# Soft alignment in three blocks of rows instead of five, with its DMA groups apart from the blocks

## The chip, the core and the metric

The kernel runs on one core of a Trainium2 chip. The metric is the device time of one execution in microseconds. Before the change three runs were timed; their median counts.

## What is computed

Two sets of 32 token sequences of 128 tokens each go through three layers:

```python
h = tok_ref(x, y, W_embed, W_proj, b_proj, W_gap, b_gap)      # soft alignment, gradient
h = h + attn_ref(layernorm(h), Wq, Wk, Wv, Wm)                # 8 heads
h = h + ffn_ref(layernorm(h), Wg, W, V, W2)                   # 8 experts, the best 2 of each token
```

The change touches the first layer alone. There `theta = zx @ zy^T` is the 128 x 128 matrix of match scores of each pair, and the result is the gradient of the alignment value with respect to `theta`:

```python
V[i, j] = theta[i-1, j-1] + logsumexp(V[i-1, j-1], V[i-1, j] + A, V[i, j-1] + A)
aln = grad(V[128, 128], theta)
```

This gradient is the posterior probability of each cell: a sum over paths from the upper left, times a sum over paths from the lower right, over the total.

## The kernel before, in words

**The alignment.** 32 pairs in two directions (forward, and backward on the reversed matrix) make 64 lanes, and each row of the matrix is cut in a left and a right half of H = 64 columns, which makes 128 partitions. The right half runs SKEW = 2 rows behind the left one, so 128 rows take STEPS = 130 steps. A step s does the following for one row, on four engines:

- VectorE: `best_from_above` (L1371) takes the maximum over the diagonal and upper neighbour, from the row above in the tile M; `best_of_row` (L1392) scans along the row and gives the best score (the gauge) in M.
- POOL: `gauge(s)` (L1205) adds the cost of the cell and writes row s % RING of the tile N; `differences(s)` (L1213) subtracts N from the neighbours in M and writes the tile C3. POOL's order is gauge(s), then differences(s - 1).
- ScalarE (ACT): `coefficients` (L964, L965) takes exponentials of C3 into one of six PSUM banks; `to_right_half` (L977) copies the last column of the left half to the first one of the right half; `copy_rows` (L972) copies six to twelve finished rows of sums from XP to X, from where they are stored.
- VectorE again: `weigh` (L1380) multiplies the sums of the row above with two of the exponentials, `sum_of_row` (L1402) scans along the row of sums XP. These two run LAG = 4 rows behind the gauge, in one program order: in iteration k of a block VectorE issues L1371 for row k, L1380 for row k - 4, L1392 for row k, L1402 for row k - 4.

The sums are linear numbers that grow by large factors, so the 130 steps are cut into BLKS = 5 blocks of ROWS = 26. A block has ROWS + LAG iterations: the first four have no sums, the last four have no gauge. Between two blocks VectorE splits each sum in exponent and mantissa, sets the mantissa back to X0 = 2^-60, and adds the logarithm of the exponent to the gauge (L1428, L1431, L1432, L1435). The new block starts from these.

**The queue of SyncE (SP).** It works in program order. First the costs: `store_costs` (L517, L518) writes 26 rows of the scores to DRAM, SP waits for it to land, and `load_costs` (L527) brings them back in the order of lanes with four DMAs; so five times, for the five blocks (the first in two pieces, rows 0 to 10 ahead, by ACT's queue). VectorE waits for the group's costs at the first row of each block. Then, for each of the first four blocks, SP waits for POOL's gauge and for ACT's copies of its 26 rows and `store_rows` (L490, L492) sends them to DRAM with eight DMAs. The last block goes in four parts (LAST: rows 0 to 11, 12 to 18, 19 to 23, 24 and 25 of it), its sums in part on ACT's queue. Between the parts SP waits for the store of the fourth block and loads rows 0 to 101 of the first four pairs (L567, L568). At the end it waits for all stores and loads the rest (L577, L580).

**The ring of N.** RING = 3 * ROWS = 78 rows. At the first row of block 3 POOL waits until block 0 has been stored, at block 4 until block 1 has.

**Behind the alignment.** `log_posterior` (L1460) adds both directions' gauges and the negative total, ACT takes the exponential, and `posterior` (L1468, L1470) multiplies the sums of both directions, 1 / X0 and that exponential. This happens for eight groups of four pairs, each ahead of its attention. Attention and experts follow, with matmuls on TensorE (L859 and L869 are the experts').

Of the kernel before, what the change touches and what calls it, by code (L numbers as in the profile page):

```python
# [5 lines left out]
def tower(nc, tok_x, tok_y, we_t, w_proj, b_proj, w_gap, b_gap, iota66, wqk_pl, wv_bd, w_m, w_g, w_up, v_up, w_down,  # L6
# [9 lines left out]
    H = T // 2  # L16
    ROWS = 26
    BLKS = 5
    STEPS = ROWS * BLKS
# [3 lines left out]
    PITCH = ROWS + 2  # L23
    RT = BLKS * PITCH
    RING = 3 * ROWS
    NEG = -100000000.0
    X0 = 2.0 ** -60
    LN2 = 0.6931471805599453
    LNX0 = 60.0 * LN2
    EXPONENT, MANTISSA, ONE = 0x7F800000, 0x007FFFFF, 1 << 23  # L30
    X0_BITS = (127 - 60) * ONE

    ctx = ExitStack()
    with ctx:
# [96 lines left out]
        free = D[:, at - (RING + 4 * ROWS) * H:at]  # L131
# [116 lines left out]
        s_th = [sem(f"s_th{c}") for c in range(BLKS)]  # L248
# [12 lines left out]
        s_lst = [sem(f"s_lst{c}") for c in range(BLKS)]  # L261
# [8 lines left out]
        s_thw = [sem(f"s_thw{c}") for c in range(BLKS)]  # L270
# [121 lines left out]
        def edge_rows(e):  # L392

            of_m = e + 1 if e + 1 < ROWS else None
            of_x = e - LAG if 1 <= e - LAG < ROWS else None
            return of_m, of_x

        m_edge, x_edge, edges = {}, {}, 0
        for i in range(BLKS):
# [3 lines left out]
            for e in range(ROWS + LAG):  # L403
                edges += 1
                of_m, of_x = edge_rows(e)
# [72 lines left out]
        def store_rows(eng, c, first, end, gauge=True, linear=True, last=False):  # L478

            for h in range(2):  # L480
                lo, hi = span(c, h)
                lo, hi = max(lo, c * ROWS + first), min(hi, c * ROWS + end)
                if lo >= hi:
                    continue
                at = slot_of(c, lo - c * ROWS + 1)
# [10 lines left out]
        LAST = (0, 12, 19, ROWS - SKEW, ROWS)  # L496
        PARTS = [(0, 7, 13, 20, ROWS)] * (BLKS - 1) + [LAST]

        def copied(i, rows):

            return 4 * i + sum(a < rows for a in PARTS[i][:-1])
        stored = [128] * (BLKS - 1) + [32 * sum(max(span(BLKS - 1, h)[0], (BLKS - 1) * ROWS + a)
                                                < min(span(BLKS - 1, h)[1], (BLKS - 1) * ROWS + b)
                                                for a, b in zip(LAST, LAST[1:]) for h in range(2))]

        @block.sync
        def _(sp):
# [13 lines left out]
            def load_costs(c, first):  # L521
                for h in range(2):
                    lo, hi = span(c, h)
                    lo = max(lo, c * ROWS + first)
# [17 lines left out]
            for c in range(BLKS - 1):  # L542
                sp.wait_ge(s_gauge, ROWS * (c + 1))
                sp.wait_ge(s_copied, copied(c, ROWS))
                store_rows(sp, c, 0, ROWS)
            def gauge_rows(first, end):

                sp.wait_ge(s_gauge, STEPS - ROWS + end)
                store_rows(sp, BLKS - 1, first, end, linear=False, last=True)

            def linear_rows(first, end):

                sp.wait_ge(s_copied, copied(BLKS - 1, end))
                store_rows(sp, BLKS - 1, first, end, gauge=False)

            DONE = (BLKS - 1) * ROWS - SKEW
# [8 lines left out]
            sp.wait_ge(s_lst[BLKS - 2], stored[BLKS - 2])  # L565
# [357 lines left out]
        def _(act):  # L923
# [55 lines left out]
            def to_right_half(i, e):  # L979

                of_m, of_x = edge_rows(e)
                if of_m is not None:
                    act.wait_ge(s_row, i * ROWS + of_m)
                    m, m_to = M[0:64, slot_of(i, of_m), H:H + 1], M[64:128, slot_of(i, of_m + SKEW), 0:1]
                if of_x is not None:
                    act.wait_ge(s_lin, i * ROWS + of_x)
# [8 lines left out]
            for i in range(BLKS):  # L995
# [866 lines left out]
```

## Time and profile before

| what | us |
|---|---|
| median of the runs | 621.96 |
| lowest and highest of the three | 618.74, 622.23 |
| span of the profiled execution | 642.8 |
| VectorE (DVE) busy in that span | 448.4 |
| ACT busy | 394.3 |
| TensorE (PE) matmuls busy | 373.1 |
| POOL busy | 303.5 |

The profiled execution is a run of its own. Its time is known as the span alone, from its first instruction to its last; what lies around the span is not in the page. In the rows below, times are in microseconds from the start of the span, a duration follows the start, L and a number is a line of the kernel, and what stands in brackets at the end of a line is the idle time of the engine before it and what ended it.

### The profile page before, as it was taken

Reading aid. Unit: us, or ns where it says so; the run is one execution under the profiler, and the core shown is the slowest. Engines: PE = TensorE matmul, PEld = TensorE weight load, DVE = VectorE, ACT = ScalarE, POOL = GpSimd, SP = SyncE. Lnnn points to the kernel's source line nnn. Section 1 sums busy time; section 2 is a strip of 40 time slices with the busy share of each in tenths; the row PEclk is TensorE's granted clock in tenths of the full one; section 3 lists DMA queues with packets and bytes.
Section 4 is the critical chain, followed back from the end, with each engine's and each line's share of the span. In section 5 each row is a group of like instructions: output and inputs, shape, how many; then the busy total and the mean of one; then the engine's idle time right before and its main releaser. Section 6 shows DMA issues by size and latency. Waiting matters only on the chain.

```text
span 642.8 us, 14076 instructions
## 1 busy us (share of the span) xinstructions
PE 373.1 (58%) x3595; PEld 326.1 (51%) x3595; DVE 448.4 (70%) x1539; ACT 394.3 (61%) x1176; POOL 303.5 (47%) x478
## 2 busy tenths in 40 slices
PE   3300000000004787877797767998888789999990
PEld 2200000000002565665566557887887789988990
DVE  4499999999957679899977745667656234343662
ACT  3266666665724888898888925556544446555650
POOL 1097979797923112132365440343454545444331
PEclk9999999999999988888888879899999989999996
DMA  5279855141664333352010010111222221214544
GB/s 113 48 143 179 150 109 106 21 87 35 150 153 130 101 116 116 113 150 73 18 35 27 30 47 14 34 48 43 52 59 64 72 58 56 59 53 117 150 131 114
DMA packets 113292, 54.26 MB, mean 84 GB/s; under 512 B 57102, under 2 KB 108942, under 8 KB 113061
## 3 DMA queue, kind: packets, MB, share of 16 engines
q1 hardware_dynamic: 103758, 43.49, 29.0%
q0 software_dynamic: 4320, 8.47, 4.0%
q10 hardware_dynamic: 5136, 1.41, 1.0%
q8 instruction: 31, 0.51, 0.3%
q14 instruction: 47, 0.38, 0.2%
HBM read 29.61 MB, written 24.19 MB: 84 GB/s over the span
## 4 chain that ended last, share of the span: by engine, by line
PE 34%; DVE 27%; issue 12%; ACT 10%; POOL 5%; DMA 5%; another core or an unknown queue 2%; SPq 1%; ACTq 1%; DVEq 1%; POOLq 0%
PE ps L859 18%; PE ps L869 7%; DVE D L1392 5%; POOL D L1213 3%; ACT sq L1071 3%; DVE D L1380 3%; DVE D L1402 2%; DVE ps L1371 2%; PE ps L781 2%; DMA D<-in_tok_x 2%; DVE mn L1525 2%; POOL D L1205 1%; PE ps L791 1%; PE ps L787 1%
## 5 line engine op out<-in xcount | busy, mean ns | idle before, releaser
L859 PE MATMUL ps<-xcol,wspace 128*128 128x128 f32 x1136 | 144.1, 281 | 20.5 <-ACT xcol L1103 15.9
L859 PEld LDWEIGHTS ps<-xcol,wspace 128*128 128x128 f32 x1136 | 134.7, 194 | 25.0 <-ACT xcol L1103 19.0
L1732 DVE TENSOR_TENSOR sq<-sq,ps 128x512 f32<-128x512 f32 x71 | 48.8, 687 | 86.9 <-PE ps L859 43.5
L1253 POOL DMA_INDIRECT xd_dram<-pay,slot x64 | 62.5, 977 | 94.2 <-ACT sq L1109 66.6
L1292 POOL DMA_INDIRECT y_dram<-ybuf,dest x71 | 69.9, 984 | 74.3 <-ACT ybuf L1117 49.5
L1213 POOL TENSOR_TENSOR D<-D 128x256 f32<-128x256 f32 x130 | 95.0, 733 | 0.0
L731 PE MATMUL ps<-zdiag,ones_f 32*128 32x32 f32 x2 | 0.6, 405 | 160.9 <-DVE zdiag L1448 160.9
L731 PEld LDWEIGHTS ps<-zdiag,ones_f 32*128 32x128 f32 x2 | 0.5, 304 | 161.2 <-DVE zdiag L1448 161.2
L1071 ACT ACTIVATE sq<-sq,mn 128x128 f32<-128x128 f32 x256 | 78.0, 393 | 0.0
L869 PE MATMUL ps<-wdn,sq 128*128 x568 | 77.0, 280 | 1.7 <-ACT ybuf L1117 1.6
L1109 ACT ACTIVATE sq<-ps 128x512 f32<-128x512 f32 x71 | 42.3, 596 | 52.6 <-PE ps L859 52.5
L869 PEld LDWEIGHTS ps<-wdn,sq 128*128 128x128 f32 x568 | 70.2, 195 | 2.5 <-issue 2.3
L977 ACT ACTIVATE D<-D 64x2 f32<-64x2 f32 (+1 forms) x154 | 31.1, 202 | 53.4 <-DVE D L1392 42.3
L1205 POOL TENSOR_TENSOR D<-D 128x64 f32<-128x64 f32 x130 | 39.9, 307 | 47.1 <-DVE D L1392 46.3
L781 PE MATMUL ps<-eye_sb,sq 128*128 128x128 f32 x256 | 42.9, 322 | 32.5 <-DVE pt L1531 19.2
L1402 DVE TENSOR_TENSOR_SCAN D<-ps,D 128x128 f32<-128x128 f32 x130 | 59.4, 457 | 1.1 <-DVE D L1380 0.3
L781 PEld LDWEIGHTS ps<-eye_sb,sq 128*128 128x128 f32 x256 | 34.6, 166 | 45.9 <-issue 37.3
L1117 ACT ACTIVATE ybuf<-ps,rowgate 128x128 f32<-128x128 f32 x71 | 26.0, 366 | 41.8 <-PE ps L869 33.4
L1392 DVE TENSOR_TENSOR_SCAN D<-ps,D 128x64 f32<-128x64 f32 x130 | 44.2, 340 | 8.4 <-DMA D<-th_dram 7.7
L1525 DVE TENSOR_REDUCE mn<-sq 128x8 f32<-128x1024 f32 x32 | 38.8, 1212 | 13.9 <-ACT sq L1064 11.1
L1126 ACT ACTIVATE wspace<-wspace 128x512 f32 x71 | 44.7, 630 | 3.7 <-PE ps L859 0.7
L1749 DVE COPY wspace<-wspace 128x512 f32 x71 | 31.1, 438 | 20.6 <-issue 9.2
(223 smaller groups left out, 816.1 us busy)
## 6 DMA issues: line engine op xcount, KB each, us to landing
stage<-xd_dram SPq DMA_DIRECT2D x71, 65.0 KB
D<-th_dram SPq DMA_DIRECT2D x14, 208.0 KB, 5.0
g_dram<-D SPq DMA_DIRECT2D x14, 208.0 KB, 4.6
x_dram<-D SPq DMA_DIRECT2D x14, 208.0 KB, 4.7
wspace<-in_w_up SPq DMA_DIRECT2D x8, 256.0 KB, 3.9
wspace<-in_v_up SPq DMA_DIRECT2D x8, 256.0 KB, 4.8
wdn<-in_w_down SPq DMA_DIRECT2D x8, 256.0 KB, 5.1
out<-thf SPq DMA_DIRECT2D x8, 256.0 KB
```

Of the source, the lines that this page charges most:

```text
L781: last = nc.tensor.transpose(ps[:, 5 + h // 4, T * (h % 4):T * (h % 4) + T], sq[n % 3][:, T * h:T * h + T], eye_sb[:])
L859: m = nc.tensor.matmul(ps[:, 3 + half, T * n:T * n + T], w[:, T * n:T * n + T], xcol[c % 2], start=True, stop=True)
L869: m = nc.tensor.matmul(ps[:, 7, 0:E], hid[c % 2][:, T * n:T * n + T], wdn[:, bass.ds(e, 1), n, :].rearrange("p e n -> p (e n)"), start=(n ...
L1071: m = nc.scalar.activation(v, v, ACT.Exp, bias=mn[:, n % 3, h:h + 1], scale=-1.0)
L1205: pool.tensor_tensor(N[:, s % RING, :], cells(M, slot_of(i, k + 1), 1, H + 1), TH[:, s, :], ALU.add).then_inc(s_gauge, 1)
L1213: pool.tensor_tensor(C3[:, k, :, :].rearrange("p (r d) c -> p r d c", d=2), bass.AP(tensor=m.tensor, offset=m.offset, ap=[m.ap[0], [H + 1, ...
L1253: pool.indirect_dma_start(xd_dram, bass.IndirectOffsetOnAxis(slot[:, q, j, k:k + 1], 0), pay[q % 3][:, k, j, :], None).then_inc(s_sc[2 * k ...
L1292: pool.indirect_dma_start(y_dram, bass.IndirectOffsetOnAxis(dest[:, w:w + 1], 0), yrow[w], None, bounds_check=2 * NB * T - 1, oob_is_err=F ...
L1392: nc.vector.tensor_tensor_scan(row(M, at), above(k), TH[:, s, :], cells(M, at, 0, 1), ALU.max, ALU.subtract).then_inc(s_row, 1)
L1402: nc.vector.tensor_tensor_scan(XP[:, k + 1, 2:PAIRS], weights_of(s)[:, 2, :], U[:, k % 2, :], linear(k + 1, 0), ALU.mult, ALU.add).then_in ...
L1525: V_.tensor_reduce(mn[:, n % 3, :], sq[n % 3][:].rearrange("p (h s) -> p h s", s=T), AX.X, ALU.min).then_inc(s_mn, 1)
L1732: V_.tensor_tensor(hid[c % 2], act_up[c % 2], ps[:, 4, :], ALU.mult).then_inc(s_hid, 1)
```

## The change

Blocks and DMA groups get separate lists. BLOCKS = (0, 43, 87, 130) cuts the steps into three blocks of 43, 44 and 43 rows; GROUPS = (0, 26, 43, 65, 87, 104, 130) cuts costs and stores into six groups. The tiles M and X hold 3 x 46 rows instead of 5 x 28, XP holds 46 instead of 28. N becomes a ring of 65 rows, C3 a ring of 16 instead of 26 rows. At rows 65, 87 and 104 POOL waits for the stores of those groups whose rows of N it is about to overwrite (group 0; groups 0 and 1; groups 1 and 2). ACT's copies follow one list, CUTS. VectorE waits for costs at the first row of each group. SP waits for the stores of all five earlier groups ahead of its first loads (L567, L568) instead of for one there and for all later. X0 becomes 2^-50, and the factor 1 / X0 goes from the product of the sums into the constant that is added to the gauges (LNX0), so that L1468 multiplies two tensors and no constant.

```diff
     H = T // 2
-    ROWS = 26
-    BLKS = 5
-    STEPS = ROWS * BLKS
+    GROUPS = (0, 26, 43, 65, 87, 104, 130)
+    NG = len(GROUPS) - 1
+    STEPS = GROUPS[-1]
+    BLOCKS = (0, 43, 87, 130)
+    BLKS = len(BLOCKS) - 1
     SKEW = 2
     FIRST = 11
     LAG = 4
-    PITCH = ROWS + 2
+    PITCH = max(b - a for a, b in zip(BLOCKS, BLOCKS[1:])) + 2
     RT = BLKS * PITCH
-    RING = 3 * ROWS
+    RING = GROUPS[3]
+    CR = 16
     NEG = -100000000.0
-    X0 = 2.0 ** -60
+    X0_EXP = 50
+    X0 = 2.0 ** -X0_EXP
+    PRODUCT_EXP = 2 * X0_EXP
     LN2 = 0.6931471805599453
-    LNX0 = 60.0 * LN2
+    LNX0 = PRODUCT_EXP * LN2
     EXPONENT, MANTISSA, ONE = 0x7F800000, 0x007FFFFF, 1 << 23
-    X0_BITS = (127 - 60) * ONE
+    X0_BITS = (127 - X0_EXP) * ONE
...
 
         PAIRS = 2 * (H + 1)
-        D = al("D", [128, 4 * H + 2 * RT * (H + 1) + PITCH * PAIRS + (STEPS + RING + 4 * ROWS) * H])
+        D = al("D", [128, 4 * H + 2 * RT * (H + 1) + PITCH * PAIRS + (STEPS + RING + 4 * CR) * H])
         at, parts = 0, []
-        for shape in ((2, 2 * H), (RT, H + 1), (RT, H + 1), (PITCH, PAIRS), (STEPS, H), (RING, H), (ROWS, 4, H)):
+        for shape in ((2, 2 * H), (RT, H + 1), (RT, H + 1), (PITCH, PAIRS), (STEPS, H), (RING, H), (CR, 4, H)):
             size = 1
...
 
             return i * PITCH + r
 
+        def slot_after(s):
+
+            i = max(i for i in range(BLKS) if BLOCKS[i] <= s)
+            return slot_of(i, s - BLOCKS[i] + 1)
+
+        def rows_of(i):
+
+            return BLOCKS[i + 1] - BLOCKS[i]
+
         def above(k):
 
...
                                       X[lanes, at:at + hi - lo, 1:H + 1]).then_inc(s_lst[c], 16)
 
         CHUNKS = 2 * NX
-        LAST = (0, 12, 19, ROWS - SKEW, ROWS)
-        PARTS = [(0, 7, 13, 20, ROWS)] * (BLKS - 1) + [LAST]
-
-        def copied(i, rows):
-
-            return 4 * i + sum(a < rows for a in PARTS[i][:-1])
-        stored = [128] * (BLKS - 1) + [32 * sum(max(span(BLKS - 1, h)[0], (BLKS - 1) * ROWS + a)
-                                                < min(span(BLKS - 1, h)[1], (BLKS - 1) * ROWS + b)
-                                                for a, b in zip(LAST, LAST[1:]) for h in range(2))]
+        LAST = (0, 12, 19, STEPS - GROUPS[-2] - SKEW, STEPS - GROUPS[-2])
+        CUTS = (0, 7, 13, 20, 26, 32, 38, 43, 51, 58, 65, 73, 80, 87, 93, 99, 104, 116, 123, 128, 130)
+
+        def copied(end):
+
+            return CUTS.index(end)
+        stored = [128] * (NG - 1) + [32 * sum(max(span(NG - 1, h)[0], GROUPS[-2] + a)
+                                              < min(span(NG - 1, h)[1], GROUPS[-2] + b)
+                                              for a, b in zip(LAST, LAST[1:]) for h in range(2))]
 
...
                 load_costs(c, 0)
 
-            for c in range(BLKS - 1):
-                sp.wait_ge(s_gauge, ROWS * (c + 1))
-                sp.wait_ge(s_copied, copied(c, ROWS))
-                store_rows(sp, c, 0, ROWS)
+            for c in range(NG - 1):
+                sp.wait_ge(s_gauge, GROUPS[c + 1])
+                sp.wait_ge(s_copied, copied(GROUPS[c + 1]))
+                store_rows(sp, c, 0, GROUPS[c + 1] - GROUPS[c])
+
             def gauge_rows(first, end):
 
-                sp.wait_ge(s_gauge, STEPS - ROWS + end)
-                store_rows(sp, BLKS - 1, first, end, linear=False, last=True)
+                sp.wait_ge(s_gauge, GROUPS[-2] + end)
+                store_rows(sp, NG - 1, first, end, linear=False, last=True)
 
             def linear_rows(first, end):
 
-                sp.wait_ge(s_copied, copied(BLKS - 1, end))
-                store_rows(sp, BLKS - 1, first, end, gauge=False)
-
-            DONE = (BLKS - 1) * ROWS - SKEW
+                sp.wait_ge(s_copied, copied(GROUPS[-2] + end))
+                store_rows(sp, NG - 1, first, end, gauge=False)
+
+            DONE = GROUPS[-2] - SKEW
 
             def rows_of_first(dst, src, d, done):
 
...
             gauge_rows(LAST[0], LAST[1])
             linear_rows(LAST[0], LAST[1])
-            sp.wait_ge(s_lst[BLKS - 2], stored[BLKS - 2])
+            for c in range(NG - 1):
+                sp.wait_ge(s_lst[c], stored[c])
             for d, gauge, linear in ((0, h0q[0], xf), (1, gb[0], xb)):
                 sp.dma_start(*rows_of_first(gauge, g_dram, d, True)).then_inc(s_ldq[0], 16)
                 sp.dma_start(*rows_of_first(linear, x_dram, d, True)).then_inc(s_ldx, 16)
             linear_rows(LAST[1], LAST[2])
             gauge_rows(LAST[2], LAST[3])
             gauge_rows(LAST[3], LAST[4])
-            for c in range(BLKS - 1):
-                sp.wait_ge(s_lst[c], stored[c])
-            sp.wait_ge(s_glst, stored[BLKS - 1])
+            sp.wait_ge(s_glst, stored[NG - 1])
             for d, gauge in ((0, h0q[0]), (1, gb[0])):
                 sp.dma_start(*rows_of_first(gauge, g_dram, d, False)).then_inc(s_ldq[0], 16)
-            sp.wait_ge(s_lst[BLKS - 1], stored[BLKS - 1])
+            sp.wait_ge(s_lst[NG - 1], stored[NG - 1])
...
-                nc.scalar.activation(w[:, 0, ::2], C3[:, k, 0, :], ACT.Exp, bias=n2a[:, 0:1]).then_inc(s_coef, 1)
-                nc.scalar.activation(w[:, 1:3, ::2], C3[:, k, 1:3, :], ACT.Exp).then_inc(s_coef, 1)
-
-            def copy_rows(i, end):
-
-                first = max(a for a in PARTS[i] if a < end)
-                act.wait_ge(s_lin, i * ROWS + end)
-                at = slot_of(i, first + 1)
-                nc.scalar.activation(X[:, at:at + end - first, 1:H + 1], XP[:, first + 1:end + 1, 3::2],
+                nc.scalar.activation(w[:, 0, ::2], C3[:, s % CR, 0, :], ACT.Exp, bias=n2a[:, 0:1]).then_inc(s_coef, 1)
+                nc.scalar.activation(w[:, 1:3, ::2], C3[:, s % CR, 1:3, :], ACT.Exp).then_inc(s_coef, 1)
+
+            def copy_rows(end):
+
+                first = CUTS[copied(end) - 1]
+                act.wait_ge(s_lin, end)
+                at, row = slot_after(first), slot_after(first) % PITCH
+                nc.scalar.activation(X[:, at:at + end - first, 1:H + 1], XP[:, row:row + end - first, 3::2],
                                      ACT.Copy).then_inc(s_copied, 1)
...
-                        copy_rows(i, e - LAG)
-                    if i == BLKS - 1 and e - LAG == LAST[3]:
-                        act.wait_ge(s_copied, copied(i, LAST[3]))
-                        store_rows(act, i, LAST[2], LAST[3], gauge=False)
-            copy_rows(BLKS - 1, ROWS)
-            act.wait_ge(s_copied, copied(BLKS - 1, ROWS))
-            store_rows(act, BLKS - 1, LAST[3], LAST[4], gauge=False)
+                        copy_rows(BLOCKS[i])
+                    summed = BLOCKS[i] + e - LAG
+                    if BLOCKS[i] < summed < BLOCKS[i + 1] and summed in CUTS:
+                        copy_rows(summed)
+                    if summed == GROUPS[-2] + LAST[3]:
+                        act.wait_ge(s_copied, copied(summed))
+                        store_rows(act, NG - 1, LAST[2], LAST[3], gauge=False)
+            copy_rows(STEPS)
+            act.wait_ge(s_copied, copied(STEPS))
+            store_rows(act, NG - 1, LAST[3], LAST[4], gauge=False)
             act.wait_ge(s_zm, 2)
-            nc.scalar.activation(lz[64:96, :], xz[64:96, :], ACT.Ln, scale=2.0 ** 60).then_inc(s_zl, 1)
...
             def gauge(s):
 
-                i, k = s // ROWS, s % ROWS
                 pool.wait_ge(s_row, s + 1)
-                if k == 0 and i > 2:
-                    pool.wait_ge(s_lst[i - 3], stored[i - 3])
-                pool.tensor_tensor(N[:, s % RING, :], cells(M, slot_of(i, k + 1), 1, H + 1), TH[:, s, :],
+                if s in GROUPS:
+                    for c in range(NG):
+                        if s >= RING and s < GROUPS[c + 1] + RING and GROUPS[c] + RING < GROUPS[GROUPS.index(s) + 1]:
+                            pool.wait_ge(s_lst[c], stored[c])
+                pool.tensor_tensor(N[:, s % RING, :], cells(M, slot_after(s), 1, H + 1), TH[:, s, :],
                                    ALU.add).then_inc(s_gauge, 1)
 
             def differences(s):
 
-                i, k = s // ROWS, s % ROWS
-                m, n = M[:, slot_of(i, k), 0:H], N[:, s % RING, :]
+                m, n = M[:, slot_after(s) - 1, 0:H], N[:, s % RING, :]
                 pool.wait_ge(s_gauge, s + 1)
...
 
                 def best_of_row(k):
-                    s, at = i * ROWS + k, slot_of(i, k + 1)
+                    s, at = BLOCKS[i] + k, slot_of(i, k + 1)
                     dve.wait_ge(s_above, s + 1)
                     if (i, k + 1) in m_edge:
                         dve.wait_ge(s_edge, m_edge[i, k + 1])
                     if s == 0:
                         dve.wait_ge(s_first, 64)
...
+                    s = BLOCKS[i] + k
                     dve.wait_ge(s_weigh, s + 1)
                     if (i, k + 1) in x_edge:
                         dve.wait_ge(s_edge, x_edge[i, k + 1])
-                    if i > 0 and k in PARTS[i - 1]:
-                        dve.wait_ge(s_copied, copied(i - 1, k + 1))
+                    if i > 0 and k == 0:
+                        dve.wait_ge(s_copied, copied(BLOCKS[i]) - 1)
...
 
                 h = h0q[q % 2]
                 dve.wait_ge(s_ldx, 32 * (q + 2))
-                link(V_.scalar_tensor_tensor(xf[:], xf[:], 1.0 / X0, xb[:, :, ::-1], ALU.mult, ALU.mult))
+                link(V_.tensor_tensor(xf[:], xf[:], xb[:, :, ::-1], ALU.mult))
                 dve.wait_ge(s_half, q + 1)
                 V_.tensor_tensor(h[:], xf[:], h[:], ALU.mult).then_inc(s_h0, 1)
 
```

## Rows read from the trace of the kernel before

**Rows 1.** The page's first line.
```profile
span 642.8 us, 14076 instructions
```

**Rows 2.** Groups of instructions, 30.7 to 181 us: busy us, mean ns; idle before, releasers.
```profile
L1213 POOL TENSOR_TENSOR D<-D 128x256 f32<-128x256 f32 x130 | 95.0, 733 | 0.0
L1402 DVE TENSOR_TENSOR_SCAN D<-ps,D 128x128 f32<-128x128 f32 x130 | 59.4, 457 | 1.1 <-DVE D L1380 0.3
L1392 DVE TENSOR_TENSOR_SCAN D<-ps,D 128x64 f32<-128x64 f32 x130 | 44.2, 340 | 8.4 <-DMA D<-th_dram 7.7
```

**Rows 3.** Time line of VectorE across the first block boundary: start, duration.
```profile
55.33 0.34 DVE L1392 TENSOR_TENSOR_SCAN D<-ps,D 128x64 f32<-128x64 f32 x1
...
59.45 0.20 DVE L1428 TENSOR_SCALAR ye<-D 128x66 int32<-128x66 int32 x1
...
60.57 0.35 DVE L1392 TENSOR_TENSOR_SCAN D<-ps,D 128x64 f32<-128x64 f32 x1
...
65.09 0.34 DVE L1392 TENSOR_TENSOR_SCAN D<-ps,D 128x64 f32<-128x64 f32 x1
...
66.10 0.34 DVE L1392 TENSOR_TENSOR_SCAN D<-ps,D 128x64 f32<-128x64 f32 x1
```

**Rows 4.** Line 1435: ns shortest/median/longest, first and last start.
```profile
L1435 DVE TENSOR_TENSOR D<-D,te x4: 227/228/228, 59.9 to 151.1; 128x66 f32<-128x66 f32 x4
```

**Rows 5.** SP's time line at the end, and its longest wait there (100 to 192 us).
```profile
169.34 1.89 SPq L492 DMA_DIRECT2D x_dram<-D  x4
...
180.63 3.07 SPq L490 DMA_DIRECT2D g_dram<-D  x6
```
```profile
SPq L492 <- ACT D L972: 0.7, 1, 0.7
```

**Rows 6.** Chain of waits behind the last stores, and VectorE's first instruction after it.
```profile
183.26 1.51 DMA g_dram<-D
...
184.80 0.03 SPq L575
```
```profile
187.16 1.30 DVE L1460 SCALAR_TENSOR_TENSOR h0q<-h0q,nvt,gb 128x128 f32<-128x128 f32 x4 [2.55 <-DMA gb<-g_dram]
```

**Rows 7.** SP's time line from costs to stores; its waits; time to landing (77 to 88).
```profile
37.76 0.58 SPq L517 DMA_DIRECT2D th_dram<-thf  x1
...
67.13 1.27 SPq L517 DMA_DIRECT2D th_dram<-thf  x1
...
77.60 1.67 SPq L490 DMA_DIRECT2D g_dram<-D  x1
...
86.42 1.24 SPq L492 DMA_DIRECT2D x_dram<-D  x1
```
```profile
SPq L527 <- DMA th_dram<-thr: 20.1, 5, 4.3
```
```profile
x_dram<-D SPq DMA_DIRECT2D x2, 192.0 KB, 4.4
```

**Rows 8.** Lines 1468 and 1470: ns shortest/median/longest, first and last start.
```profile
L1468 DVE SCALAR_TENSOR_TENSOR xf<-xf,xb x8: 679/684/686, 188.4 to 301.1; 128x512 f32<-128x512 f32 x8
```
```profile
L1470 DVE TENSOR_TENSOR h0q<-xf,h0q x8: 693/837/2270, 189.2 to 301.8; 128x512 f32<-128x512 f32 x8
```

**Rows 9.** Time lines of VectorE and POOL in a steady row and in a long one.
```profile
66.74 0.26 DVE L1371 SCALAR_TENSOR_TENSOR ps<-D,n2a 128x64 f32<-128x64 f32 x1
...
76.87 0.79 DVE L1371 SCALAR_TENSOR_TENSOR ps<-D,n2a 128x64 f32<-128x64 f32 x1
```
```profile
66.80 0.72 POOL L1213 TENSOR_TENSOR D<-D 128x256 f32<-128x256 f32 x1
...
76.87 0.70 POOL L1213 TENSOR_TENSOR D<-D 128x256 f32<-128x256 f32 x1
```

**Rows 10.** Two stretches: PE, PEld, DVE, ACT, POOL busy (count), granted clock, DMA share, GB/s.
```profile
181.00:240.00 59.00, 33.13 (x268) 22.43 (x269) 39.26 (x119) 36.70 (x98) 14.43 (x22) 0.97 0.42 124
240.00:300.00 60.00, 45.54 (x543) 34.55 (x546) 55.48 (x172) 51.77 (x141) 14.16 (x21) 0.86 0.42 121
```

More of the change, by code:

```diff
@@ L130, in tower @@
         U, M, X, XP, TH, N, C3 = parts
-        free = D[:, at - (RING + 4 * ROWS) * H:at]
+        free = D[:, at - (RING + 4 * CR) * H:at]
         tokx = TH[0:V3, SKEW:SKEW + NB * T // H, :].rearrange("p a c -> p (a c)").bitcast(i32)
@@ L247, in tower @@
         s_thr = sem("s_thr")
-        s_th = [sem(f"s_th{c}") for c in range(BLKS)]
+        s_th = [sem(f"s_th{c}") for c in range(NG)]
         s_gap = sem("s_gap")
@@ L260, in tower @@
         s_ren = sem("s_ren")
-        s_lst = [sem(f"s_lst{c}") for c in range(BLKS)]
+        s_lst = [sem(f"s_lst{c}") for c in range(NG)]
         s_glst = sem("s_glst")
@@ L269, in tower @@
         s_tokx = [sem(f"s_tokx{k}") for k in range(2)]
-        s_thw = [sem(f"s_thw{c}") for c in range(BLKS)]
+        s_thw = [sem(f"s_thw{c}") for c in range(NG)]
         s_qkh = sem("s_qkh")
@@ L390, in beside, with edge_rows @@
                            ap=[a.ap[0], [b.offset - a.offset, 2]] + [list(x) for x in a.ap[1:]])
-        def edge_rows(e):
-            of_m = e + 1 if e + 1 < ROWS else None
-            of_x = e - LAG if 1 <= e - LAG < ROWS else None
+        def edge_rows(i, e):
+            of_m = e + 1 if e + 1 < rows_of(i) else None
+            of_x = e - LAG if 1 <= e - LAG < rows_of(i) else None
             return of_m, of_x
@@ L402, in tower @@
                 m_edge[i, 2] = x_edge[i, 2] = edges
-            for e in range(ROWS + LAG):
+            for e in range(rows_of(i) + LAG):
                 edges += 1
-                of_m, of_x = edge_rows(e)
+                of_m, of_x = edge_rows(i, e)
                 if of_m:
@@ L481, in store_rows @@
                 lo, hi = span(c, h)
-                lo, hi = max(lo, c * ROWS + first), min(hi, c * ROWS + end)
+                lo, hi = max(lo, GROUPS[c] + first), min(hi, GROUPS[c] + end)
                 if lo >= hi:
                     continue
-                at = slot_of(c, lo - c * ROWS + 1)
+                at = slot_after(lo)
                 for d in range(2):
@@ L523, in load_costs @@
                     lo, hi = span(c, h)
-                    lo = max(lo, c * ROWS + first)
+                    lo = max(lo, GROUPS[c] + first)
                     for d in range(2):
@@ L1000, in _ @@
                          beside(M[0:64, first, H:H + 1], linear(0, H)[0:64]))
-                for e in range(ROWS + LAG):
+                for e in range(rows_of(i) + LAG):
                     to_right_half(i, e)
-                    if 0 <= e - 2 < ROWS:
+                    if 0 <= e - 2 < rows_of(i):
                         coefficients(i, e - 2)
                     if i > 0 and e == 3:
-                        copy_rows(i - 1, ROWS)
-                    if e - LAG in PARTS[i][1:-1]:
-                        copy_rows(i, e - LAG)
-                    if i == BLKS - 1 and e - LAG == LAST[3]:
-                        act.wait_ge(s_copied, copied(i, LAST[3]))
-                        store_rows(act, i, LAST[2], LAST[3], gauge=False)
-            copy_rows(BLKS - 1, ROWS)
-            act.wait_ge(s_copied, copied(BLKS - 1, ROWS))
-            store_rows(act, BLKS - 1, LAST[3], LAST[4], gauge=False)
+                        copy_rows(BLOCKS[i])
[8 more added lines that the diff above has]
+            store_rows(act, NG - 1, LAST[3], LAST[4], gauge=False)
             act.wait_ge(s_zm, 2)
-            nc.scalar.activation(lz[64:96, :], xz[64:96, :], ACT.Ln, scale=2.0 ** 60).then_inc(s_zl, 1)
+            nc.scalar.activation(lz[64:96, :], xz[64:96, :], ACT.Ln, scale=2.0 ** X0_EXP).then_inc(s_zl, 1)
             logs = [0]
@@ L1218, in _ @@
             for i in range(BLKS):
-                gauge(i * ROWS)
-                for s in range(i * ROWS + 1, i * ROWS + ROWS):
+                gauge(BLOCKS[i])
+                for s in range(BLOCKS[i] + 1, BLOCKS[i + 1]):
                     gauge(s)
                     differences(s - 1)
-                differences(i * ROWS + ROWS - 1)
-            for c in range(BLKS):
+                differences(BLOCKS[i + 1] - 1)
+            for c in range(NG):
                 pool.wait_ge(s_lst[c], stored[c])
-            pool.wait_ge(s_glst, stored[BLKS - 1])
+            pool.wait_ge(s_glst, stored[NG - 1])
             pool.memset(msk[:, 4, :], 0.0)
@@ L1374, in weigh @@
                 def weigh(k):
-                    need(dve, s_lin, i * ROWS + k)
-                    dve.wait_ge(s_coef, 2 * (i * ROWS + k + 1))
+                    need(dve, s_lin, BLOCKS[i] + k)
+                    dve.wait_ge(s_coef, 2 * (BLOCKS[i] + k + 1))
                     if k == 0:
@@ L1389, in best_of_row @@
                         dve.wait_ge(s_first, 64)
-                    if s == FIRST or (k == 0 and i > 0):
-                        dve.wait_ge(s_th[i], 64)
+                    if s == FIRST or s in GROUPS[1:]:
+                        dve.wait_ge(s_th[0 if s == FIRST else GROUPS.index(s)], 64)
                     nc.vector.tensor_tensor_scan(row(M, at), above(k), TH[:, s, :], cells(M, at, 0, 1),
@@ L1399, in sum_of_row @@
                         dve.wait_ge(s_edge, x_edge[i, k + 1])
-                    if i > 0 and k in PARTS[i - 1]:
-                        dve.wait_ge(s_copied, copied(i - 1, k + 1))
+                    if i > 0 and k == 0:
+                        dve.wait_ge(s_copied, copied(BLOCKS[i]) - 1)
+                    if i > 0 and k == CUTS[copied(BLOCKS[i]) - 1] - BLOCKS[i - 1] - 1:
+                        dve.wait_ge(s_copied, copied(BLOCKS[i]))
                     nc.vector.tensor_tensor_scan(XP[:, k + 1, 2:PAIRS], weights_of(s)[:, 2, :], U[:, k % 2, :], linear(k + 1, 0),
                                                  ALU.mult, ALU.add).then_inc(s_lin, 1)
-                for k in range(ROWS + LAG):
-                    if k < ROWS:
+                for k in range(rows_of(i) + LAG):
+                    if k < rows_of(i):
                         best_from_above(k)
```

43 lines of the change are left out of this document (21 added, 22 removed).

## The prediction

> **What bounds the kernel now.** I read the page's head first, for the span [rows 1]. The reader is to hold it against the runs: the page gives no time beside the span for the profiled execution, and the median of the three runs, 621.96 us, lies 20.8 us (3.2%) under it. So the profiled execution is a slowed one, and I cannot see where. I work out a difference in its own microseconds, 642.8 before, and carry the difference over to the median unscaled. Scaled by 621.96/642.8 it would be 3% smaller, 0.2 us here.
>
> Next I read the groups of instructions of the alignment stretch, 30.7 to 181 us [rows 2]. VectorE (DVE) issues its two scans 130 times each with 8.4 and 1.1 us of idle time in all, and 7.7 of the 8.4 is the wait for the first costs, before row 0. POOL's big subtraction has no idle time before it. So nothing but VectorE's own order of instructions, with POOL close behind it, sets the pace of a row.
>
> Then the time line of VectorE across one block boundary [rows 3], where the price of a block can be read. L1392 is the first scan of a row, one per row. Inside a block its starts lie 1.01 us apart (65.09, 66.10). The last one of block 0 starts at 55.33 and the first of block 1 at 60.57. In between the sums of the last LAG = 4 rows run alone, then the four renormalising instructions from 59.45, and then the first four rows of the next block run without the sums of others beside them. By 65.09 the pace is back. From 55.33 to 65.09 there are six row steps, and six at 1.01 us would be 6.06 us. They take 9.76.
>
> **A boundary costs 9.76 - 6.06 = 3.70 us.** A second way to the same number: the renormalisation ends with L1435, and its four starts run from 59.9 to 151.1 [rows 4], so blocks repeat every 30.4 us. 26 rows at 1.01 are 26.26, which leaves 4.14. In these three periods VectorE loses about 0.5 us twice in a way that has nothing to do with the boundary (below, [rows 9]), some 0.35 per period, which leaves 3.8. I take 3.70.
>
> Last, what comes after the rows. The chain of waits and SyncE's time line [rows 5, 6] show that the alignment does not end with VectorE. SP waits for ACT's copy of the sums (0.7 us, before 169.34), and from there it issues its tail almost without a gap: four stores, four loads, eight stores, six stores until 183.7. The last store lands 1.51 us after its issue, the loads go out, and L1460 starts at 187.16 after 2.55 us of idle time that a DMA ended. So SP's queue is the last one here, but its tail hangs on a copy of rows 104 to 115, which hangs on VectorE's row 120.
>
> **The change part by part.**
>
> Blocks. Of four boundaries two go: 2 x 3.70 = 7.40 us. The 130 rows stay, and rows that ran alone in a lead or a tail now run at 1.01 us in the middle of a block, which is already in the difference. VectorE loses 8 instructions of renormalisation, also in it. The cut at row 104 and the parts after it (12, 7, 5, 2 rows) are as before, so ACT's copy of rows 104 to 115 still follows row 120, and SP's tail moves with VectorE: 7.40 us earlier.
>
> Copies. There were 5 x 4 = 20 copies by ACT and there are 20 (21 cuts). They still stand a whole LAG behind the rows: 0.
>
> SP's waits at the tail. Before the loads of the first four pairs SP waited on one store semaphore; now it waits on five. A wait that is already met costs SP 0.03 us (L575, [rows 6]) to some 0.04 with the gap to the next: +0.16 us on the tail, while the four waits that go stood beside a landing store and bought nothing.
>
> Groups. There are six groups of costs and stores instead of five: six more DMAs to bring the costs in and eight more stores, on SP, beside the row loop. The group before the last (87 to 103) has 17 rows and not 26, but its sums are copied behind row 108 in mid-block, one row later than at a block start; it starts about 1 us later and is shorter by a third, so SP reaches the wait for the copy of rows 104 to 115 no later. Cost 0 as long as costs come ahead of VectorE and stores free the ring ahead of POOL; the ring is the first rival.
>
> Differences in a ring of 16 rows (CR) and the gauge in one of 65 rows: no instruction more. The waits for stores at rows 65, 87 and 104 are POOL's. Behind them in POOL's queue stand that row's addition and the subtractions, and for those wait ACT's exponentials and then VectorE's L1380.
>
> Posterior. L1468 takes 0.684 us as an operation of two tensors and a constant; the nearest row for two tensors alone is L1470 on the same shape, 0.693 at its shortest [rows 8]. Eight times 0.01 is +0.1 us. From below: no two-operand row of this shape is shorter, so no gain is in sight. From above: L1470's median of 0.837 would give 8 x 0.15 = 1.2 us, but L1468's own longest is 0.686 in the same places. I take 0.
>
> Sum: -7.40 + 0.16 = **-7.24 us**. The span goes to 635.6, the median to 614.7 (1.2%).
>
> **The rivals.**
>
> *The ring stalls POOL at row 65.* SP stores group 0 only after all costs are loaded. Before, four groups of costs took SP from 37.76 to 77.60 [rows 7], and the last store of group 0 went out at 86.42 and landed 4.4 us later, 13.2 us after 77.60. After, five groups carry the same rows. If bytes alone count, the costs end near 77.6 again. With one more wait of 4.0 us for a landing store (20.1 us in 5) they end at 81.6. If each group costs the mean of the four, 9.96, whatever its rows, they end at 87.6, and at the price of the longest (67.13 to 77.60, 10.5) at 90.1. Group 0 has then landed at 90.8, 94.8, 100.8 or 103.3. When POOL wants the slots: row 42 starts at 55.33 + 17 x 1.01 = 72.5, six steps over the boundary bring row 48 at 82.3, 17 more bring row 65 at 99.4, and its addition follows at 99.8. Only the two dear ends miss it, by 1.0 and 3.5 us; the middle, 2.3 us lost, gives 617.0. Before, the first slot was used again at row 78, behind 120 us, so a cover of 30 us shrinks to 5 at the value that I take (94.8, since the wait of 4.0 us is the one part of a group that the rows show as not falling with its size).
>
> *POOL and VectorE fall out of step (the slower side).* The row's first instruction, L1371, reads M twice. In the steady rows it starts 0.06 us ahead of POOL's subtraction (66.74 and 66.80). At 76.87 both start together, and L1371 takes 0.79 instead of 0.26: 0.53 us lost [rows 9]. This happened twice in some 110 full rows (the other time near 139 us), and the next row was back in step each time. If longer blocks kept losing it, one row in five of the 112 full rows, it would be 22 x 0.53 = 11.7 us: 614.7 + 11.7 = 626.4. From 14 lost rows on the change is slower than before. Against it: nothing drifts within a block; the step is 1.01 from the sixth row on to the last. For it: the lead is only 0.06 us, and a slip of that size is enough. The Trainium skill (SBUF — State Buffer, Who interferes with whom) says that a VectorE instruction with two inputs in SBUF and a POOL instruction that reads SBUF exclude each other, whichever starts first holding the port to its end. The trace agrees: the blocked L1371 ends 0.79 us after 76.87, when POOL's 0.70 are over. By that rule the first to start would win each row anew.
>
> *Given back after the alignment.* The stretch from 181 to 240 us ran at a mean granted clock of 0.97 of the full 2.4 GHz, the next at 0.86, a mixture of 2.4 and 1.2 GHz [rows 10]. If the work, begun earlier, met the lower mean through the whole first stretch, 33.13 us of matmuls would grow by 33.13 x (0.97/0.86 - 1) = 4.2 us: 618.9. For it: both stretches run the same loop, at two means. Against it: every wait behind 187.16 is on data that moves along.
>
> **How the numbers follow.** Forecast (two boundaries gone, nothing else): 0.66, with 611 to 617.5 as its own range (the two lost rows gone or one more, and the 3.2 us by which the three runs differ). Ring at row 65: 0.10, at 617.0. Given back: 0.10, at 618.9. Out of step: 0.07, at 626.4. The rest, 0.07, is what I have not thought of, on both sides. The range 611 to 620.5 takes in the first three and leaves out the fourth and half the rest. About 1% (6.2 us, below 615.7) can be told from no change here. The forecast lies only 1 us beyond that, so I give it three quarters and a bit of its 0.66 there, with some of the rest: faster 0.58. Within 1%: 0.34 (what is left of the forecast, the ring, given back). Slower: 0.08.
>
> **What would show it.** Right: two renormalisations instead of four; L1392 from first to last some 7.4 us shorter; 1.01 us from row to row through 39 rows; L1460 first at about 179.9; no idle time of POOL before L1205 at rows 65, 87, 104; the same distance from L1460 to the end. Wrong: POOL idle by a DMA at row 65; L1371's mean above 0.30 us; the stretch behind L1460 longer than 455.6 us by more than 1.

## The result and the profile after

The changed kernel takes 651.70 us (median of four runs, 649.12 to 654.80), the kernel before 620.41 in the same comparison: 31.3 us more, ratio 1.0507, 95% interval 1.0479 to 1.0535. The forecast was 614.7 us. It lies on the wrong side.

The profiled execution of the changed kernel took 652.74 us, with a span of 649.9. The 642.8 of [rows 1] belong to an execution that was slow behind the alignment: a second profile of the kernel before (below) has a span of 617.4 and the same alignment to 0.2 us. So the rows of the alignment that the forecast rests on stand, and the alignment's end can be compared directly.

The page of the kernel after, its span, and line 1477 (L1460 before), the instruction that begins the posterior behind the alignment:

```profile
span 649.9 us, 14082 instructions
```

```profile
L1477 DVE SCALAR_TENSOR_TENSOR h0q<-h0q,nvt,gb x32: 331/345/1986, 216.8 to 315.1; 128x128 f32<-128x128 f32 x32
```

It starts at 216.8 us and not at 187.16 [rows 6]. So 29.6 of the 31.3 us were lost inside the alignment. Where, the waits of VectorE and of POOL say (what waited, for what: us in all, times, longest). L1407 is the first scan of a row (L1392 before), L1395 the weighing of the sums (L1380 before), L1221 POOL's addition in `gauge(s)` (L1205 before):

```profile
DVE D L1395 <- ACT ps L979: 23.4, 1, 23.4
DVE D L1407 <- DMA D<-th_dram: 21.7, 2, 14.2
```

```profile
POOL D L1221 <- DMA x_dram<-D: 24.4, 1, 24.4
```

VectorE has two waits that the kernel before does not have [rows 2: 7.7 us in all, before row 0], of 14.2 and 23.4 us, and behind the second stands POOL's. Time line of VectorE after the change, around both, and at the first boundary between them:

```profile
70.55 0.35 DVE L1407 TENSOR_TENSOR_SCAN D<-ps,D 128x64 f32<-128x64 f32 x1 [14.21 <-DMA D<-th_dram]
...
71.56 0.34 DVE L1407 TENSOR_TENSOR_SCAN D<-ps,D 128x64 f32<-128x64 f32 x1
...
86.70 0.36 DVE L1407 TENSOR_TENSOR_SCAN D<-ps,D 128x64 f32<-128x64 f32 x1
...
91.96 0.35 DVE L1407 TENSOR_TENSOR_SCAN D<-ps,D 128x64 f32<-128x64 f32 x1
...
96.40 0.34 DVE L1407 TENSOR_TENSOR_SCAN D<-ps,D 128x64 f32<-128x64 f32 x1
...
115.72 0.35 DVE L1407 TENSOR_TENSOR_SCAN D<-ps,D 128x64 f32<-128x64 f32 x1
...
140.07 0.29 DVE L1395 TENSOR_TENSOR D<-D,ps 128x128 f32<-128x128 f32 x1 [23.45 <-ACT ps L979]
140.27 0.35 DVE L1407 TENSOR_TENSOR_SCAN D<-ps,D 128x64 f32<-128x64 f32 x1
...
206.45 0.35 DVE L1407 TENSOR_TENSOR_SCAN D<-ps,D 128x64 f32<-128x64 f32 x1
```

Row 26 waits for its costs: it starts at 70.55, 14.3 us later than a step of 1.01 would put it. Row 68 starts 24.55 us behind row 67, 23.5 too late: POOL stands at row 65 until the store of group 0 has landed (24.4 us), VectorE runs on by what LAG allows and then stands too. POOL's time line has the wait before row 65's addition:

```profile
138.47 0.29 POOL L1221 TENSOR_TENSOR D<-D 128x64 f32<-128x64 f32 x1 [24.37 <-DMA x_dram<-D]
```

The boundary from 86.70 to 96.40 takes 9.70 us for six steps, as forecast (9.76, [rows 3]). From first to last, L1407 takes 175.8 us where it took 145.7: 14.3 + 23.5 - 2 x 3.70 = 30.4, measured 30.1.

Why both DMAs are late stands in SP's time line after the change (start, duration of the issue). L531 and L532 are the two stores of a group of costs; L541, the four loads behind them, goes out when both stores have landed:

```profile
37.78 0.34 SPq L531 DMA_DIRECT2D th_dram<-thf  x1
38.16 11.23 SPq L532 DMA_DIRECT2D th_dram<-thr  x1
65.21 1.91 SPq L541 DMA_DIRECT2D D<-th_dram  x4
67.16 0.45 SPq L531 DMA_DIRECT2D th_dram<-thf  x1
67.65 0.49 SPq L532 DMA_DIRECT2D th_dram<-thr  x1
73.85 1.99 SPq L541 DMA_DIRECT2D D<-th_dram  x4
...
85.23 0.38 SPq L531 DMA_DIRECT2D th_dram<-thf  x1
85.65 12.82 SPq L532 DMA_DIRECT2D th_dram<-thr  x1
114.32 1.91 SPq L541 DMA_DIRECT2D D<-th_dram  x4
```

The group of 22 rows (from 67.16) has its costs stored and landed 6.7 us later. The groups of 17 rows, the smallest of all, take 27.4 us (37.78 to 65.21) and 29.1 us (85.23 to 114.32), and SP's first store of group 0 goes out at 125.34. What the DMA engines did meanwhile, in stretches (the last three numbers are the granted clock, the mean share of the 16 DMA engines that was busy, GB/s):

```profile
49.00:65.00 16.00, 0.00 (x0) 0.00 (x0) 7.34 (x30) 5.23 (x24) 7.62 (x15) 1.00 0.07 22
65.00:74.00 9.00, 0.00 (x0) 0.00 (x0) 3.45 (x14) 1.86 (x10) 2.98 (x6) 1.00 0.70 142
...
98.00:114.00 16.00, 0.00 (x0) 0.00 (x0) 16.00 (x65) 11.67 (x49) 15.95 (x33) 1.00 0.07 22
```

One engine of 16 at full work would be a share of 0.06. So theory A: a store of 17 rows goes out on one DMA engine.

### The profile page after: what moved, and what is told of

Read it like the earlier page. It is cut to its first block, busy times and chain, and to the rows that moved or that the text cites. A ratio compares the mean times of both kernels' runs of the same rounds, so it can differ in the third digit from the quotient of the medians.

```text
span 649.9 us, 14082 instructions
## 1 busy us (share of the span) xinstructions
PE 363.8 (56%) x3595; PEld 322.3 (50%) x3595; DVE 445.4 (69%) x1531; ACT 395.0 (61%) x1166; POOL 304.7 (47%) x478
## 4 chain that ended last, share of the span: by engine, by line
PE 33%; DVE 20%; DMA 19%; issue 8%; ACT 7%; POOL 7%; SPq 5%; DVEq 1%; ACTq 0%; POOLq 0%
PE ps L873 17%; DMA th_dram<-thr 13%; PE ps L883 8%; POOL D L1228 4%; ACT sq L1086 3%; DMA D<-in_tok_x 2%; SPq L541 2%; DVE mn L1542 2%; POOL D L1221 2%; ACT sq L1079 2%; DVE D L1407 1%; DVE st L1491 1%; SPq L504 1%; PE ps L795 1%; PE ps L862 1%
## 5 line engine op out<-in xcount | busy, mean ns | idle before, releaser
L1221 POOL TENSOR_TENSOR D<-D 128x64 f32<-128x64 f32 x130 | 41.0, 315 | 76.4 <-DVE D L1407 51.2
L991 ACT ACTIVATE D<-D 64x2 f32<-64x2 f32 (+1 forms) x144 | 29.1, 202 | 58.5 <-DVE D L1407 51.5
L1419 DVE TENSOR_TENSOR_SCAN D<-ps,D 128x128 f32<-128x128 f32 x130 | 60.9, 469 | 0.4
L1407 DVE TENSOR_TENSOR_SCAN D<-ps,D 128x64 f32<-128x64 f32 x130 | 45.8, 352 | 22.1 <-DMA D<-th_dram 21.7
L795 PE MATMUL ps<-eye_sb,sq 128*128 128x128 f32 x256 | 41.1, 314 | 32.0 <-DVE pt L1548 19.5
L978 ACT ACTIVATE ps<-D,n2a 128x64 f32<-128x64 f32 x130 | 39.6, 305 | 27.9 <-POOL D L1228 26.7
L795 PEld LDWEIGHTS ps<-eye_sb,sq 128*128 128x128 f32 x256 | 32.9, 160 | 45.3 <-issue 34.0
L1395 DVE TENSOR_TENSOR D<-D,ps 128x128 f32<-128x128 f32 x130 | 37.7, 290 | 23.9 <-ACT ps L979 23.4
```

The lines of the kernel that those rows point to most:

```text
L795: last = nc.tensor.transpose(ps[:, 5 + h // 4, T * (h % 4):T * (h % 4) + T], sq[n % 3][:, T * h:T * h + T], eye_sb[:])
L1221: pool.tensor_tensor(N[:, s % RING, :], cells(M, slot_after(s), 1, H + 1), TH[:, s, :], ALU.add).then_inc(s_gauge, 1)
L1407: nc.vector.tensor_tensor_scan(row(M, at), above(k), TH[:, s, :], cells(M, at, 0, 1), ALU.max, ALU.subtract).then_inc(s_row, 1)
L1419: nc.vector.tensor_tensor_scan(XP[:, k + 1, 2:PAIRS], weights_of(s)[:, 2, :], U[:, k % 2, :], linear(k + 1, 0), ALU.mult, ALU.add).then_in ...
```

## The experiments

Three theories stood against each other. A: the row count 17 sends the store to one engine. B: a sixth group, with its own store, landing and load, is one too many in SP's queue. C: the ring of 65 rows is too small by itself. Times are medians; ratios are against the kernel before, run beside it (619.2 to 620.2 us).

**The 17 rows sent as 16 and 1.** In `store_costs`:

```diff
-                sp.dma_start(th_dram[0][:, lo:hi, :]...
+                parts = ((lo, lo + 16), (lo + 16, hi)) if hi - lo == 17 else ((lo, hi),)
+                for a, b in parts:
+                    sp.dma_start(th_dram[0][:, a:b, :]...
```

> The changed kernel, with each cost store of 17 rows sent as 16 rows and 1 row. Theory A (row count: a store of 17 rows goes out on one of the 16 DMA engines, as its stretch shows 22 GB/s at a DMA share of 0.07): both waits go, at row 26 (14.3 us) and behind row 65 (23.5 us), and the two boundaries remain as gain: 613, within 611 to 616. Theory B (one more group with its own round trip is too many for SP's queue): little changes, 645 or more. Theory C (the ring of 65 rows is too small by itself): the wait behind row 65 stays, 634 to 638.

611.92 us, ratio 0.9864 (0.9840 to 0.9889): A holds, B and C fall. SP's time line of this kernel:

```profile
37.75 0.48 SPq L533 DMA_DIRECT2D th_dram<-thf  x1
38.28 0.62 SPq L534 DMA_DIRECT2D th_dram<-thr  x1
38.95 2.35 SPq L533 DMA_DIRECT2D th_dram<-thf  x1
41.34 1.98 SPq L534 DMA_DIRECT2D th_dram<-thr  x1
44.94 1.92 SPq L543 DMA_DIRECT2D D<-th_dram  x4
...
80.71 2.04 SPq L543 DMA_DIRECT2D D<-th_dram  x4
82.85 1.20 SPq L504 DMA_DIRECT2D g_dram<-D  x1
```

The same 17 rows land in 7.2 us although they are now four DMAs and not two. SP is through with the costs at 82.8 us, and POOL's addition (L1223 here) waits for no DMA any more.

**The larger ring.** `RING = GROUPS[4]`, 87 rows, the rest as in the change.

> The changed kernel with a ring of 87 instead of 65 rows of the gauge, the stores of 17 rows as they are. Theory A: the wait at row 26 stays (VectorE idle about 14 us), POOL no longer waits behind row 65, since group 0 is needed only at row 87, some 2 us after it has landed: 651.7 - 23.5 = 628, within 626 to 632. Theory C (the ring is the cause of all): 613 to 616. Theory B: like A.

624.75 us, ratio 1.0077 (1.0050 to 1.0104). POOL's wait is gone, VectorE's at row 26 is not:

```profile
DVE D L1407 <- DMA D<-th_dram: 21.9, 2, 14.4
```

So the ring alone is not the cause. It is what carried the lateness of SP's queue over to the rows: 27 us of the loss go with it, 3.5 more than the wait itself, which puts the time 1.3 below the range that I gave. In the profiled executions L1477 starts 22.5 us earlier than in the change (194.3 against 216.8), so what goes beyond the wait does not stand in the alignment; behind L1477 it is 427.8 us against 433.1. Why that stretch was shorter is left open: over the ten traces other than the first of before it lies between 427.8 and 433.3 us, with three blocks and with five.

**17 rows in the kernel before.** Its second group of 26 rows is stored as 17 and 9:

```diff
-                sp.dma_start(th_dram[0][:, lo:hi, :]...
+                parts = ((lo, lo + 17), (lo + 17, hi)) if lo == ROWS else ((lo, hi),)
+                for a, b in parts:
+                    sp.dma_start(th_dram[0][:, a:b, :]...
```

> The kernel before, with one edit: the costs of its second group of 26 rows are stored as 17 and 9 rows. Theory A: these stores land about 27 us after 37.8, VectorE waits some 10 us at row 26, nothing else is late: 630, within 627 to 634. Theory B: two more DMAs on SP, no wait: 620 to 622.

633.98 us, ratio 1.0228 (1.0198 to 1.0258): with five blocks, five groups and the old ring, 13.8 us go to this row count. The wait is 13.57 us and not 10. Some 2 us of that come from SP, which is held up a second time, in the issue of the nine rows, so that the loads go out at 67.19 and not at 65.21 as in the change. The rest lies between the loads and VectorE's start at 74.18, 7.0 us against 5.3 in the change, where the loads bring 17 rows and not 26:

```profile
38.32 11.29 SPq L520 DMA_DIRECT2D th_dram<-thr  x1
49.66 12.72 SPq L519 DMA_DIRECT2D th_dram<-thf  x1
...
67.19 2.08 SPq L529 DMA_DIRECT2D D<-th_dram  x4
```
```profile
74.18 0.35 DVE L1394 TENSOR_TENSOR_SCAN D<-ps,D 128x64 f32<-128x64 f32 x1 [13.57 <-DMA D<-th_dram]
```

**The same split at 16 and 10**, as a control for the two more DMAs (17 replaced by 16 in the edit above).

> The kernel before, with the costs of its second group of 26 rows stored as 16 and 10 rows: as many DMAs as with 17 and 9. Theory A (row count): 16 and 10 rows land in about 4 us each as others do, VectorE waits nowhere: 620, within 618.5 to 622. Theory B (a store more in the chain is what costs): as with 17 and 9 rows, 630 or more.

619.06 us, ratio 0.9983 (0.9961 to 1.0004): no difference.

**Row counts alone.** A kernel that leaves out all computation and has nothing but stores and loads, one at a time:

```python
COUNTS = (26, 24, 23, 22, 19, 18, 17, 16, 13, 32)
...
for c, n in enumerate(COUNTS):
    sp.dma_start(th_dram[:, 0:n, :].rearrange("b i j -> i b j"), rows[0:n, :, :]).then_inc(s_st[c], 16)
    sp.wait_ge(s_st[c], 16)
    sp.dma_start(back[0:32, 0:n, :], th_dram[:, 0:n, 0:64]).then_inc(s_ld[c], 16)
    sp.wait_ge(s_ld[c], 16)
```

> All computation is left out, the output is zeros. One store after the other from SBUF to DRAM, each waited for, of 26, 24, 23, 22, 19, 18, 17, 16, 13 and 32 rows of 32 x 512 bytes, and behind each a load to 32 partitions. Theory A: 17, 19 and 23 rows take 14, 15 and 18 us or so, all others 3 to 8 us. Theory B: time grows with the rows alone, 2.5 us to 7 us, 17 between 16 and 18. The loads take 2.5 to 5 us throughout.

SP's time line; L32 is a store, L34 the load behind it, which goes out when the store has landed:

```profile
13.97 0.39 SPq L32 DMA_DIRECT2D th_dram<-rows  x1
17.84 0.33 SPq L34 DMA_DIRECT2D back<-th_dram  x1
20.64 0.30 SPq L32 DMA_DIRECT2D th_dram<-rows  x1
24.45 0.30 SPq L34 DMA_DIRECT2D back<-th_dram  x1
27.15 0.22 SPq L32 DMA_DIRECT2D th_dram<-rows  x1
45.62 0.30 SPq L34 DMA_DIRECT2D back<-th_dram  x1
...
54.69 0.22 SPq L32 DMA_DIRECT2D th_dram<-rows  x1
70.14 0.30 SPq L34 DMA_DIRECT2D back<-th_dram  x1
72.54 0.27 SPq L32 DMA_DIRECT2D th_dram<-rows  x1
76.27 0.30 SPq L34 DMA_DIRECT2D back<-th_dram  x1
78.60 0.22 SPq L32 DMA_DIRECT2D th_dram<-rows  x1
92.55 0.30 SPq L34 DMA_DIRECT2D back<-th_dram  x1
94.84 0.30 SPq L32 DMA_DIRECT2D th_dram<-rows  x1
98.81 0.30 SPq L34 DMA_DIRECT2D back<-th_dram  x1
```

From a store's start to the load behind it: 26 rows 3.87 us, 24 rows 3.81, 23 rows 18.47, (22 rows, left out, 3.78), 19 rows 15.45, 18 rows 3.73, 17 rows 13.95, 16 rows 3.97. 13 rows take 4.21 and 32 rows 3.89. The three slow counts are the primes above 16, and their time grows with the rows, by some 0.8 us a row. Two such stores one behind the other, as a group of 17 rows has them, would take 2 x 13.95 = 27.9 us by this, and the change shows 27.4 and 29.1. Stretches of this kernel, the first while 17 rows are under way, the second while 16 are (at the end: granted clock, share of the 16 DMA engines, GB/s):

```profile
78.70:92.50 13.80, 0.00 (x0) 0.00 (x0) 1.00 0.07 20
94.90:98.80 3.90, 0.00 (x0) 0.00 (x0) 1.00 0.49 67
```

The Trainium skill (DMA: Bandwidth & Descriptors, Why a DMA increments its semaphore by 16 and not by 1) states the rule: a DMA runs on the largest number of engines, at most 16, that divides the slowest dimension (of more than one element) of both its patterns. By that rule 26, 24, 22 and 18 rows would run on 13, 12, 11 and 9 engines, and 17, 19 and 23 on one. The trace agrees: 0.07 of 16 engines and 20 to 22 GB/s while the 17 rows are under way. Among the fast counts no difference by the number of engines shows at this size (18 rows, 9 engines by that rule, 3.73 us; 16 rows, 16 engines, 3.97).

**18 rows instead of 17**, one row stored twice, one DMA as in the change:

```diff
-                store_costs(GROUPS[c], min(GROUPS[c + 1], T), s_thw[c])
+                end = GROUPS[c + 1] + (GROUPS[c + 1] - GROUPS[c] == 17)
+                store_costs(GROUPS[c], min(end, T), s_thw[c])
```

> The changed kernel, with each cost store of 17 rows made one row longer (18 rows, the last one stored twice), one DMA as in the change. Theory A: 18 rows land in 3.7 us by the row counts measured alone, both waits go: 612, within 610 to 615. If it was not the row count but the splitting in two DMAs that helped: 645 or more.

610.42 us, ratio 0.9845 (0.9810 to 0.9880): more rows, less time.

**Cuts moved by one row.** GROUPS = (0, 26, 42, 64, 86, 104, 130), BLOCKS = (0, 42, 86, 130), CUTS to match.

> The changed kernel with its cuts moved by one row: blocks (0, 42, 86, 130), groups (0, 26, 42, 64, 86, 104, 130), ring 64, so that no cost store has 17 rows (26, 16, 22, 22, 18, 24) and none is split. Theory A: 612, within 610 to 615, as with 16 rows and 1 row.

611.15 us, ratio 0.9860 (0.9826 to 0.9894). With this one the three blocks give what they promise, by cuts moved one row and with no row stored twice or apart. It, the 18 rows, and the 16 and 1 rows can't be told apart by these runs; all three beat both the kernel before and the change.

**The product with a constant again**, on top of 16 and 1 rows.

```diff
-                link(V_.tensor_tensor(xf[:], xf[:], xb[:, :, ::-1], ALU.mult))
+                link(V_.scalar_tensor_tensor(xf[:], xf[:], 1.0, xb[:, :, ::-1], ALU.mult, ALU.mult))
```

> The changed kernel with the 17 rows stored as 16 and 1, and L1468's product as an operation with a constant again (the constant is 1). The prediction's step: the two forms cost the same, 612 as without this edit, within 611 to 613.5. Rival: the two-operand product is worth the 1 us by which 611.9 lies below the forecast's 7.24 us: 613 or more, and the product's row is longer than 0.70 us.

612.46 us, ratio 0.9891 (0.9853 to 0.9928), within its first range. The row settles it: the product takes 682 ns in the mean with two operands (16 and 1 rows) and 682 with the constant. The two-operand product is worth nothing.

**The larger ring, on top of 16 and 1 rows.**

> The changed kernel with the 17 rows stored as 16 and 1, and a ring of 87 rows. Once the costs are on time, the ring of 65 makes POOL wait nowhere, so the larger one changes nothing: 611.9, within 610 to 614, and POOL's idle time before L1223 ends by VectorE alone. If the ring still cost something at 65 rows: 607 to 610.

614.25 us, ratio 0.9891 (0.9856 to 0.9927), a quarter of a microsecond above the range; its runs spread from 610.46 to 615.92. POOL's idle time before its addition is VectorE's alone in both kernels, and the row scans take 137.7 us in both. A larger ring brings nothing once the costs are on time. In the profiled executions this kernel is 3.3 us longer than with 16 and 1 rows alone; 1.4 of that stand in VectorE's wait for the last gauges behind the rows (3.87 us against 2.44), the rest behind the alignment. What makes that wait longer was not tried.

**The kernel before again**, for a second profile.

> The kernel before, unchanged, for a second profile. If the 22 us by which the stretch behind L1460 was longer in the first profile of before (455.6 us) than in that of the changed kernel (433.1 us) belong to that one execution, it is 428 to 434 us now and the span 615 to 621. If they belong to the kernel before, it is about 455 us again.

```profile
187.33 1.20 DVE L1460 SCALAR_TENSOR_TENSOR h0q<-h0q,nvt,gb 128x128 f32<-128x128 f32 x4 [2.60 <-DMA gb<-g_dram]
```

The span is 617.4 us, which leaves 430.1 behind the start of L1460: the first of the two cases.

## Why the prediction was wrong

The step that failed is "Groups": I priced six groups of costs at 0 "as long as costs come ahead of VectorE", and in the ring's rival I bounded what a group can cost from above by the dearest group of the trace, 10.5 us [rows 7]. That bound came from groups of 26 and 24 rows, and no row showed how the price of a group goes with its rows. I took it for granted that a group with fewer rows is at most as dear. A group of 17 rows cost 27.4 and 29.1 us, against a price of 0 and a bound of 10.5, and with that neither condition of the 0 held: costs came later than VectorE wanted them, and stores later than POOL did. The rule cited above from the Trainium skill (DMA: Bandwidth & Descriptors) would have told it from the row count alone, and I did not weigh it.

- The ring at row 65 was the right place and the right mechanism, with a chance of 0.10 and a price of 2.3 us. Its price was 23.5, because the two groups of 17 rows put off the stores by 42 us (first store at 125.34 us, and at 82.85 with 16 and 1 rows). With the row count mended, the costs ended at 82.8 us, against my 81.6, and the ring held, as I had taken it to.
- The wait of VectorE at row 26 (14.3 us) I did not price at all: its own costs came too late.
- The boundary's 3.70 us was right: 9.70 us for six steps in the changed kernel, 3.64 above six at 1.01. The gain of two boundaries is there in the rows of all five kernels without a store of 17 rows: their row scans take 137.2 to 137.7 us, where they took 145.7, and L1460's like starts 7.2 to 8.7 us earlier than in the second profile of before. The whole times scatter more: by the medians these five gain 8.3 (16 and 1 rows), 9.5 (18 rows), 8.7 (cuts moved), 7.4 (constant) and 5.0 us (larger ring), against 7.24. With 16 and 1 rows the scans take 8.1 us less; the surplus over 7.4 is one of two long rows, the one near 76.9 us, which falls away, and 0.2 us at one old boundary.
- The tail moved with VectorE: with 16 and 1 rows L1460's like starts at 178.67 against 187.16, 8.5 us, with SP's queue last as before (2.44 us of idle time where [rows 6] have 2.55):

```profile
178.67 1.23 DVE L1479 SCALAR_TENSOR_TENSOR h0q<-h0q,nvt,gb 128x128 f32<-128x128 f32 x4 [2.44 <-DMA gb<-g_dram]
```

- Out of step did not come: with 16 and 1 rows it is 1.01 us from row to row inside the blocks, with one long row (1.58 us, row 97) where the kernel before has two. The rows bear out the blocking in one direction: in the steady row of [rows 9] L1371 runs for the first 0.20 us of POOL's subtraction, which takes 0.72 us there and 0.70 in the long row, so these rows do not show POOL held back.
- Given back is not shown: behind L1460's like stand 433.1 us in the change and 431.4 with 16 and 1 rows, 430.1 before, all within the 427.8 to 433.3 of the ten traces.
- The two-operand product was worth 0, as taken.

## What to carry to other kernels

When a change alters the size of a transfer, look at what the new count divides by before taking the old price as a bound: 17 rows took some three and a half times as long as 16 or 18. Choose a number of rows (or of whatever is outermost) that has a large divisor up to 16, or pad or split it: here 13, 16, 18, 22, 24, 26 and 32 rows took 3.7 to 4.2 us, and 17, 19 and 23 rows 13.9 to 18.5. And a queue that waits for its own transfers hands one slow DMA to everything behind it, so that the same fault is paid twice, here at row 26 and again in the ring.

## What the runs showed that was not expected

- What stands behind a slow store in SP's queue can hold SP in its own issue: SP spent 11.23 and 12.82 us in the issue of the second store of 17 rows, where the second stores of 22 rows took 0.49 and 2.93. The first store of a pair took 0.34 and 0.38 us to issue, and one of 17 rows with nothing ahead of it 0.22. In the kernel before with 17 and 9 rows SP was held in the third issue too, 12.72 us for nine rows. What holds it was not tried.
- The long row is no accident. In the three traces of five blocks without slow stores and the one with them, steps of 1.56 to 1.59 us stand at rows 43 and 96, to the row, though the times differ by up to 14 us; in all six traces of three blocks cut at 43 and 87 there is one, at row 97, though it starts between 134.3 and 172.5 us, and with cuts at 42 and 86 there is none. So it goes with the place in the program, not with the DMA traffic of the moment. What makes that place slow was not tried.
